# One-pass fp16 quantisation, low halves of the transposed inputs on GpSimd, and the maxima's scaling as a tensor_tensor

## The chip, the cores and the metric

The kernel runs on one core of a Trainium2 chip. The metric is the device time of one execution in microseconds, median of several. The engines are TensorE (PE), VectorE (DVE), ScalarE (ACT), GpSimd (POOL) and SyncE (SP), which issues the DMAs; in rows, PEld is TensorE's weight load. All engines run their own instruction lists and meet through semaphores.

## The reference

One transformer block, fp32, for a batch of 32 rows of 256 tokens with 512 features. It is a cross attention, in which the normalised context is added to the keys and values, and a feed-forward network with quantised weights and activations:

```python
xn, ln = layernorm(ctx, gm, bm), layernorm(layernorm0(x), gl, bl)
q = heads(ln @ Wq) * 8;  k, v = heads(concat([xn, ln]) @ Wkv)      # 8 heads of 64, 512 keys
x = x + tanh(g_xattn) * (softmax(q @ k.T) @ v @ Wout)
# feed-forward: bit_linear rounds each token's activations to 127 / max|.| and weights to -1, 0, 1
h = bit_linear(layernorm0(x), w1)           # 512 -> 2048
h = silu(depthwise_conv1d(h, conv_w, conv_b))   # three taps along the tokens
x = x + tanh(g_ffn) * bit_linear(h, w2)     # 2048 -> 512
```

## The kernel before

The work is a software pipeline over batch rows. Iteration t works on the projections of row t (flag a in the code), the attention of row t - 1 (b), the output projection, second normalisation, first quantisation and half of the first feed-forward product of row t - 2 (c), the rest of row t - 3 (d), and it normalises the inputs of row t + 1 (n). Iterations -1 to 3 and 30 to 34 are written out; between them a hardware loop runs two iterations per turn. In each iteration every engine has an order written out by hand, and it never leaves that order: an instruction that waits holds up everything behind it on its engine.

To keep fp32 accuracy with 16-bit matmuls, each operand is split into a high and a low fp16 half (`_h`, `_l`), and a product takes three matmuls. ACT writes a high half as a copy, and the low half is source minus high half. For the inputs of the projections it goes like this, four times a row (j = 0 to 3: twice context, twice x): PE transposes the normalised input into PSUM, ACT applies the affine part into `zT` (`kv_affine`, L748; two buffers, so that j waits for `kvT_lo` of j - 2), ACT copies it to `kvT_h` (`kv_hi`, L756), and DVE subtracts into `kvT_l` (`kv_lo`, L1002). PE's products `q`, `k` and `v` of the row (L383 to L385) start when all four low halves are there.

The attention works on 8 units a row. For each, PE makes the scores (`sim`, L436), DVE takes minus the maximum (`scores_max`, `nmax`, L972) and scales it to `nbias` (L976), ACT computes the exponentials (`exp`, L714) and their normalisation (L720), PE transposes the probabilities (L448), and ACT and DVE write their halves `pT_h` (L730) and `pT_l` (`probs_lo`, L990). `out_hi` (ACT, L738) and `out_lo` (DVE, L996) do the same for the output of a pair of heads.

In the feed-forward part DVE quantises the normalised row in `first_quant`: two passes over 128x512 multiply by the token's scale and add the magic number 12582912, which rounds (L1051), and one pass over 128x1024 subtracts it and writes bf16 (L1055). PE transposes (`quantised`, L554), ACT copies to bf16 (`quant_copy`, L792), and PE multiplies (`f1`, L570). The products are scaled by DVE (`product`, L1083), then come the three taps of the convolution: the middle one on POOL (`middle_tap`, two instructions for each j, L1328), the outer two on DVE (`taps`, L1090 and L1094, two instructions each), the silu on ACT (L780), the maxima on DVE (`channel_max`, L1103; `second_scale`), the spreading of the scales by PE (`second_scales`, L538) and ACT (`scale_rows`, L786), the scaling on POOL (`hidden_scaled`, four instructions over 128x1024, L1346), and the rounding on DVE (`second_quant`, L1075). `ctx_norm` and `x_norm` (L952) normalise the next row's inputs on DVE.

POOL's list in an iteration is: middle_tap 4 to 7, the power of the second normalisation, hidden_scaled(0), the context's power (L1317, L1319), hidden_scaled(1) to (3), the power of x, middle_tap 0 to 3. Ahead of iteration 1 it also rounds the feed-forward weights (`add_magic` L1299 and `take_magic` L1303 on 128x4096, seven instructions there).

## Time and profile before

| what | value |
|---|---|
| time, median of 3 runs | 2684.8 us (2683.07 to 2688.44) |
| span of the profiled execution | 2674.6 us |
| the span's distance to the median | 10.2 us |
| PE busy | 2334.5 us, 87% |
| DVE busy | 2483.1 us, 93% |
| ACT busy | 1611.3 us, 60% |
| POOL busy | 885.0 us, 33% |
| DMA | 83.60 MB, 31 GB/s in the mean |

The span runs from the first to the last instruction of one profiled execution; its own device time was not recorded apart, so it stands against the median of the three runs. Busy time counts an instruction also while it waits for access to a memory, so a long instruction isn't always a slow one. All starts and ends below are microseconds from the start of the span.

### The profile page before, as it was taken

To read this page: it belongs to the slowest core of one execution; us is meant where nothing else is said; L and a number is where in the kernel's file an instruction comes from. 1 tells how busy PE (TensorE), PEld (TensorE's weight loads), DVE (VectorE), ACT (ScalarE), POOL (GpSimd) and SP (SyncE) were. 2 spreads that over 40 slices of the span, in tenths; PEclk is the share of its full clock that TensorE was granted. 3 is DMA by queue.
4 is the path that set the end of the run, shared out by engine and by line. 5 is a ranking of instruction groups with operands and counts; after the bars stand their busy time and mean duration, and the time that the engine had idled before them with its cause. 6 is when DMAs were issued, how large, how long until landed. Compare 5 with 4: busy or idle time off the path is not lost.

```text
span 2674.6 us, 47958 instructions
## 1 busy us (share of the span) xinstructions
PE 2334.5 (87%) x16200; PEld 1378.6 (52%) x16200; DVE 2483.1 (93%) x4173; ACT 1611.3 (60%) x2922; POOL 885.0 (33%) x847
## 2 busy tenths in 40 slices
PE   5899998988989888999988989898899889899854
PEld 2455555555555555555555555555555555555532
DVE  4779999999999999999999999999998999999997
ACT  5557665566666556666556666556666556666630
POOL 2203243333233333233333324333323333323343
PEclk9899999999999999999999999999999999999986
DMA  6000001000010000000000010000000000000000
GB/s 220 17 33 17 33 33 34 25 10 33 32 34 33 26 18 24 34 33 34 32 18 17 33 34 33 34 24 9 33 33 34 33 25 9 32 32 17 17 16 16
DMA packets 46362, 83.60 MB, mean 31 GB/s; under 512 B 9184, under 2 KB 9184, under 8 KB 45536
## 3 DMA queue, kind: packets, MB, share of 16 engines
q1 hardware_dynamic: 43440, 71.36, 7.8%
q10 hardware_dynamic: 2608, 8.39, 0.8%
q8 instruction: 157, 2.57, 0.4%
q14 instruction: 157, 1.29, 0.2%
HBM read 62.96 MB, written 16.78 MB: 30 GB/s over the span
## 4 chain that ended last, share of the span: by engine, by line
DVE 58%; issue 19%; PE 18%; ACT 2%; DVEq 1%; DMA 0%; SPq 0%; POOL 0%; ACTq 0%; POOLq 0%
DVE nmax L972 8%; DVE amaxc L1103 7%; DVE late L1090 6%; DVE pT_l L990 4%; DVE late L1094 4%; PE gen L579 4%; DVE kv L1008 4%; DVE late L1083 4%; PE gen L383 3%; PE gen L384 3%; PE gen L385 3%; DVE late L1075 2%; PE gen L570 2%; DVE kvT_l L1002 2%; DVE late L1025 2%
## 5 line engine op out<-in xcount | busy, mean ns | idle before, releaser
L1328 POOL TENSOR_SCALAR late<-late,cw,cb 128x256 f32<-128x256 f32 x512 | 447.6, 882 | 728.0 <-DVE late L1083 645.3
L714 ACT ACTIVATE probs<-sim_ps,nbias 128x512 f32<-128x512 f32 x512 | 346.8, 683 | 272.3 <-DVE nbias L976 271.9
L1346 POOL TENSOR_TENSOR late<-late,sc 128x1024 f32<-128x1024 f32 x126 | 313.3, 2510 | 583.4 <-ACT sc L786 583.4
L720 ACT ACTIVATE probs<-probs,rinv 128x512 f32<-128x512 f32 x512 | 340.9, 718 | 47.1 <-DVE rinv L983 47.1
L730 ACT ACTIVATE pT_h<-pT_ps 128x1024 f16<-128x1024 f32 x256 | 260.7, 1018 | 129.0 <-PE pT_ps L448 121.7
L448 PE MATMUL pT_ps<-identf,probs 128*128 128x128 f32 x2048 | 277.3, 279 | 55.8 <-DVE pT_l L990 53.5
L972 DVE TENSOR_REDUCE nmax<-sim_ps 128x2 f32<-128x1024 f32 x256 | 310.2, 1212 | 12.6 <-PE sim_ps L436 12.6
L570 PE MATMUL gen<-xqT,wT 128*128 128x256 bf16 x2048 | 271.3, 277 | 55.5 <-DVE kv L1008 49.2
L990 DVE SCALAR_TENSOR_TENSOR pT_l<-pT_ps,pT_h 128x1024 f16<-128x1024 f32 x256 | 310.8, 1214 | 3.8 <-ACT pT_h L730 3.4
L448 PEld LDWEIGHTS pT_ps<-identf,probs 128*128 128x128 f32 x2048 | 222.7, 141 | 132.5 <-issue 110.3
L1090 DVE SCALAR_TENSOR_TENSOR late<-late,cw 128x256 f32<-128x256 f32 x512 | 228.2, 486 | 36.4 <-issue 26.8
L570 PEld LDWEIGHTS gen<-xqT,wT 128*128 128x128 bf16 x2048 | 198.3, 99 | 112.6 <-DVE kv L1008 58.9
L776 ACT ACTIVATE kv<-gen 128x512 f16<-128x512 f32 x128 | 76.0, 594 | 288.1 <-PE gen L385 288.1
L1094 DVE SCALAR_TENSOR_TENSOR late<-late,cw 128x256 f32<-128x256 f32 x512 | 244.8, 518 | 0.0
L579 PE MATMUL gen<-wT,late 128*128 128x512 bf16 x1024 | 228.9, 382 | 8.0 <-DVE late L1075 8.0
L1103 DVE TENSOR_REDUCE amaxc<-late 128x128 f32<-128x2048 f32 x64 | 232.9, 3642 | 1.1 <-ACT late L780 1.1
L383 PE MATMUL gen<-wkv_h,kvT_h 128*128 128x512 f16 x512 | 219.4, 429 | 5.3 <-DVE kv L1008 3.1
L436 PE MATMUL sim_ps<-kv,q 64*128 64x512 f16 x1536 | 212.4, 383 | 7.9 <-ACT probs L714 7.0
L384 PE MATMUL gen<-wkv_l,kvT_h 128*128 128x512 f16 x512 | 219.1, 428 | 0.0
L385 PE MATMUL gen<-wkv_h,kvT_l 128*128 128x512 f16 x512 | 217.5, 425 | 0.0
L1008 DVE SCALAR_TENSOR_TENSOR kv<-gen,kv 128x512 f16<-128x512 f32 x256 | 174.6, 682 | 36.3 <-ACT kv L776 30.5
L383 PE MATMUL gen<-kvT_h,wkv_h 128*128 128x512 f16 x512 | 195.5, 382 | 3.8 <-DVE q L1008 2.9
(125 smaller groups left out, 4660.7 us busy)
## 6 DMA issues: line engine op xcount, KB each, us to landing
cin<-in_ctx SPq DMA_DIRECT2D x32, 512.0 KB, 3.3
xin<-in_x SPq DMA_DIRECT2D x32, 512.0 KB, 3.8
late<-in_x SPq DMA_DIRECT2D x32, 512.0 KB, 3.5
out<-late SPq DMA_DIRECT2D x64, 256.0 KB, 2.1
late<-in_L_ffn_w ACTq DMA_DIRECT2D x1, 4096.0 KB, 17.7
wT<-in_L_xattn_Wkv SPq DMA_DIRECT2D x1, 2048.0 KB, 12.0
late<-in_L_ffn_w ACTq DMA_DIRECT2D x1, 2048.0 KB, 8.7
wT<-in_L_ffn_w ACTq DMA_DIRECT2D x1, 2048.0 KB, 8.1
```

Source lines behind the costliest of these rows:

```text
L383: nc.tensor.matmul(ps, lh, rh, start=(i == 0), stop=False)
L448: mm = nc.tensor.transpose(pT_ps[:, h, kt, :], probs[:, unit % 2, h, kt * P:(kt + 1) * P], identf[:, :])
L570: mm = nc.tensor.matmul(bank("f1", j)[:, i * S:(i + 1) * S], w1T[:, d, c], xqT[:, d, :], start=(d == 0), stop=(d == DT - 1))
L579: mm = nc.tensor.matmul(bank("f2", j), hq[:, c, j * P:(j + 1) * P], w2T[:, c, :], start=(c == 0), stop=(c == CT - 1))
L714: nc.scalar.activation(probs[:, s % 2, h, :], sim_ps[:, h, :], ACT.Exp, bias=nbias[:, s % 2, h:h + 1], scale=SIM_SC, accum_out=psums[:, s ...
L720: nc.scalar.activation(probs[:, s % 2, h, :], probs[:, s % 2, h, :], ACT.Copy, scale=rinv[:, s % 2, h:h + 1]) \
L972: nc.vector.tensor_reduce(nmax[:, s % 2, :], sim_ps[:, :, :], AX.X, ALU.max, negate=True).then_inc(sig.max_ready, 1)
L990: nc.vector.scalar_tensor_tensor(half[0], pT_ps[:, :, :, :].rearrange("p h k n -> p (h k) n"), P_SC, half[1], ALU.mult, ALU.subtract) \
L1090: nc.vector.scalar_tensor_tensor(y[:, c, :], u[:, j % 4, c % 2, 0:S], cw[:, c, 0:1], y[:, c, :], ALU.mult, ALU.add) \
L1094: nc.vector.scalar_tensor_tensor(y[:, c, :], u[:, j % 4, c % 2, 2:S + 2], cw[:, c, 2:3], y[:, c, :], ALU.mult, ALU.add) \
L1103: nc.vector.tensor_reduce(amaxc[:, r], y[:, :, r].rearrange("p c n -> p n c"), AX.X, ALU.max, apply_absolute_value=True) \
L1328: nc.gpsimd.tensor_scalar(y[:, c, :], u[:, j % 4, c % 2, 1:S + 1], cw[:, c, 1:2], cb[:, c:c + 1], ALU.mult, ALU.add) \
```

## The change

Three edits.

1. The first quantisation takes one pass. x times scale plus 1536 is written as fp16, whose neighbours there are whole numbers, so the write rounds. The values (1409 to 1663) are transposed as fp16, and ACT's copy out of PSUM subtracts 1536 by its bias and writes bf16. L1055 and the semaphore `xq_magic` are gone.
2. `kv_lo` moves from DVE to POOL: (0) and (1) between middle_tap(5) and (6), (2) and (3) between middle_tap(6) and (7).
3. `nbias` is written by a tensor_tensor with a constant tile `simsc` in place of a tensor_scalar with a constant.

```diff
--- before.py
+++ after.py
+SHIFT16 = 1536.0
...
-        identb = sb("identb", [P, P], BF16)
+        identh = sb("identh", [P, P], F16)
+        simsc = sb("simsc", [P, 2])
...
-        xq = sb("xq", [P, TT, D], BF16)
+        xq = sb("xq", [P, TT, D], F16)
...
             def quantised(t):
-                pe.wait_ge(sig.xq_ready, t - 1)
+                pe.wait_ge(sig.xq_ready, TT * (t - 1))
...
-                        mm = nc.tensor.transpose(ps[:, c, tt * P:(tt + 1) * P], xq[:, tt, c * P:(c + 1) * P], identb[:, :])
+                        mm = nc.tensor.transpose(ps[:, c, tt * P:(tt + 1) * P], xq[:, tt, c * P:(c + 1) * P], identh[:, :])
...
-                nc.scalar.activation(xqT[:, :, :].rearrange("p c n -> p (c n)"), bank("xqT", 0).bitcast(BF16), ACT.Copy).then_inc(sig.xqT_ready, 1)
+                nc.scalar.activation(xqT[:, :, :].rearrange("p c n -> p (c n)"), bank("xqT", 0).bitcast(F16), ACT.Copy, bias=-SHIFT16).then_inc(sig.xqT_ready, 1)
...
-                nc.vector.tensor_scalar(nbias[:, s % 2, :], nmax[:, s % 2, :], SIM_SC, None, ALU.mult).then_inc(sig.nbias_ready, 1)
+                nc.vector.tensor_tensor(nbias[:, s % 2, :], nmax[:, s % 2, :], simsc[:, :], ALU.mult).then_inc(sig.nbias_ready, 1)
...
             def first_quant(t):
                 b = t - 2
                 dve.wait_ge(sig.s1_ready, b + 1)
-                for tt in range(TT):
-                    nc.vector.tensor_scalar(x1n[:, tt, :], x1n[:, tt, :], s1[:, tt:tt + 1], MAGIC, ALU.mult, ALU.add).then_inc(sig.xq_magic, 1)
-                dve.wait_ge(sig.xq_magic, TT * (b + 1))
                 if due(b):
                     dve.wait_ge(sig.xqT_psum, b)
-                nc.vector.tensor_scalar(xq[:, :, :], x1n[:, :, :], MAGIC, None, ALU.subtract).then_inc(sig.xq_ready, 1)
+                for tt in range(TT):
+                    nc.vector.tensor_scalar(xq[:, tt, :], x1n[:, tt, :], s1[:, tt:tt + 1], SHIFT16, ALU.mult, ALU.add).then_inc(sig.xq_ready, 1)
...
+            nc.gpsimd.memset(simsc[:, :], SIM_SC).then_inc(sig.identf_ready, 1)
...
+            def kv_lo(t, j):
+                pool.wait_ge(sig.kvT_hi, 4 * t + j + 1)
+                pool.sem_inc(sig.passed, 1)
+                part, tok = j % 2, slice(S * (j // 2), S * (j // 2) + S)
+                nc.gpsimd.tensor_tensor(kvT_l[:, 2 * part:2 * part + 2, tok], zT[:, j % 2, :, :], kvT_h[:, 2 * part:2 * part + 2, tok], ALU.subtract) \
+                    .then_inc(sig.kvT_lo, 1)
...
                 if d:
                     middle_tap(t, 4)
                     middle_tap(t, 5)
+                if a:
+                    kv_lo(t, 0)
+                    kv_lo(t, 1)
+                if d:
                     middle_tap(t, 6)
+                if a:
+                    kv_lo(t, 2)
+                    kv_lo(t, 3)
+                if d:
                     middle_tap(t, 7)
```

The definition and the four calls of `kv_lo` in DVE's list are removed, at j = 0 behind scores_max(1), 1 behind product(6), 2 behind product(7), and 3 behind sums_inverse(2).

## Rows read from the trace of the kernel before

**Rows 1.** The page's first line.
```profile
span 2674.6 us, 47958 instructions
```

**Rows 2.** Busy times, granted clock and DMA in a steady stretch (us).
```profile
600.00:1200.00 600.00, 541.45 (x3798) 319.11 (x3796) 572.86 (x975) 381.25 (x696) 197.23 (x192) 0.97 0.09 30
```

**Rows 3.** One POOL line from 600 us on: durations ns, first and last start.
```profile
L1317 POOL TENSOR_SCALAR nve<-nmv x26: 191/192/192, 634.6 to 2594.0; 128x2 f32<-128x2 f32 x26
```

**Rows 4.** Groups by line, DVE: count, busy us, mean ns, idle before.
```profile
L976 DVE TENSOR_SCALAR nbias<-nmax 128x2 f32<-128x2 f32 x256 | 79.4, 310 | 13.9
L1055 DVE TENSOR_SCALAR xq<-x1n 128x1024 bf16<-128x1024 f32 x32 | 75.7, 2365 | 1.1
```

**Rows 5.** Single lines, DVE: durations ns min/median/max, first and last start.
```profile
L976 DVE TENSOR_SCALAR nbias<-nmax x256: 168/169/2402, 70.2 to 2569.2; 128x2 f32<-128x2 f32 x128
L1090 DVE SCALAR_TENSOR_TENSOR late<-late,cw x512: 459/478/705, 201.4 to 2642.2; 128x256 f32<-128x256 f32 x171
```

**Rows 6.** Timeline, DVE, 731 to 745 us: start, length, instruction, count.
```profile
731.15 0.86 DVE L1051 TENSOR_SCALAR x1n<-x1n,s 128x512 f32<-128x512 f32 x2
732.04 2.75 DVE L1055 TENSOR_SCALAR xq<-x1n 128x1024 bf16<-128x1024 f32 x1
...
736.55 1.40 DVE L976 TENSOR_SCALAR nbias<-nmax 128x2 f32<-128x2 f32 x1
...
739.33 1.47 DVE L1075 TENSOR_SCALAR late<-late 128x1024 bf16<-128x1024 f32 x1
...
744.03 1.10 DVE L952 TENSOR_SCALAR cin<-cin,cmv,crs 128x512 f32<-128x512 f32 x2
```

**Rows 7.** Timeline, POOL, the same stretch.
```profile
731.73 2.51 POOL L1346 TENSOR_TENSOR late<-late,sc 128x1024 f32<-128x1024 f32 x1 [18.72 <-ACT sc L786]
...
735.57 2.35 POOL L1346 TENSOR_TENSOR late<-late,sc 128x1024 f32<-128x1024 f32 x1
...
737.89 5.13 POOL L1346 TENSOR_TENSOR late<-late,sc 128x1024 f32<-128x1024 f32 x2
```

**Rows 8.** Timelines, PE and ACT, the same stretch.
```profile
732.32 0.82 PE L436 MATMUL sim_ps<-kv,q 64*128 64x512 f16 x6
...
734.25 1.02 ACT L730 ACTIVATE pT_h<-pT_ps 128x1024 f16<-128x1024 f32 x1
```

**Rows 9.** Timeline, DVE, 692 to 707 us.
```profile
692.37 0.69 DVE L1002 TENSOR_TENSOR kvT_l<-zT,kvT_h 128x512 f16<-128x512 f32 x1 [0.32 <-issue]
...
694.86 0.40 DVE L996 SCALAR_TENSOR_TENSOR oT_l<-pv_ps,oT_h 128x256 f16<-128x256 f32 x1
...
706.21 0.87 DVE L1090 SCALAR_TENSOR_TENSOR late<-late,cw 128x256 f32<-128x256 f32 x2
```

**Rows 10.** Timelines, ACT, POOL and PE, the same stretch.
```profile
693.91 0.38 ACT L738 ACTIVATE oT_h<-pv_ps 128x256 f16<-128x256 f32 x1
...
700.74 0.63 ACT L756 ACTIVATE kvT_h<-zT 128x512 f16<-128x512 f32 x1
...
694.47 2.24 POOL L1328 TENSOR_SCALAR late<-late,cw,cb 128x256 f32<-128x256 f32 x2 [3.64 <-DVE late L1083]
...
703.94 0.27 PE L383 MATMUL gen<-kvT_h,wq_h 128*128 128x256 f16 x1
```

**Rows 11.** Timelines of all four, iteration 1, 78 to 97 us.
```profile
81.00 3.69 POOL L1299 TENSOR_SCALAR late<-late,wscale 128x4096 f32<-128x4096 f32 x1 [13.35 <-DVE wscale L910]
...
92.86 3.60 POOL L1303 TENSOR_SCALAR late<-late 128x4096 f32<-128x4096 f32 x1
...
81.96 3.27 DVE L1002 TENSOR_TENSOR kvT_l<-zT,kvT_h 128x512 f16<-128x512 f32 x1
...
78.19 1.02 ACT L748 ACTIVATE zT<-gen,affine 128x256 f32<-128x256 f32 x2
...
84.28 0.63 ACT L756 ACTIVATE kvT_h<-zT 128x512 f16<-128x512 f32 x1
...
89.29 0.39 PE L383 MATMUL gen<-kvT_h,wq_h 128*128 128x256 f16 x1 [4.31 <-DVE kvT_l L1002]
```

More of the change, by code:

```diff
@@ L225, in build @@
             d1_ready = sem("d1_ready")
-            xq_magic = sem("xq_magic")
             xq_ready = sem("xq_ready")
@@ L547, in quantised @@
             def quantised(t):
-                pe.wait_ge(sig.xq_ready, t - 1)
+                pe.wait_ge(sig.xq_ready, TT * (t - 1))
                 if free := bank_free(t, "xqT", 0):
                     pe.wait_ge(*free)
-                ps = bank("xqT", 0).bitcast(BF16).rearrange("p (c n) -> p c n", c=DT)
+                ps = bank("xqT", 0).bitcast(F16).rearrange("p (c n) -> p c n", c=DT)
                 for c in range(DT):
                     for tt in range(TT):
-                        mm = nc.tensor.transpose(ps[:, c, tt * P:(tt + 1) * P], xq[:, tt, c * P:(c + 1) * P], identb[:, :])
+                        mm = nc.tensor.transpose(ps[:, c, tt * P:(tt + 1) * P], xq[:, tt, c * P:(c + 1) * P], identh[:, :])
                 mm.then_inc(sig.xqT_psum, 1)
@@ L997, in out_lo @@
                     .then_inc(sig.oT_lo, 1)
-            def kv_lo(t, j):
-                dve.wait_ge(sig.kvT_hi, 4 * t + j + 1)
-                part, tok = j % 2, slice(S * (j // 2), S * (j // 2) + S)
-                nc.vector.tensor_tensor(kvT_l[:, 2 * part:2 * part + 2, tok], zT[:, j % 2, :, :], kvT_h[:, 2 * part:2 * part + 2, tok], ALU.subtract) \
-                    .then_inc(sig.kvT_lo, 1)
             def low(ps, lo, hi, hi_ready, count, done):
@@ L1146, in iteration @@
                     scores_max(t, 1)
-                if a:
-                    kv_lo(t, 0)
                 if b:
@@ L1152, in iteration @@
                     product(t, 6)
-                if a:
-                    kv_lo(t, 1)
                 if b:
@@ L1168, in iteration @@
                     product(t, 7)
-                if a:
-                    kv_lo(t, 2)
                 if d:
@@ L1174, in iteration @@
                     sums_inverse(t, 2)
-                if a:
-                    kv_lo(t, 3)
                 if at(t, 0):
@@ L1289, in _ @@
             nc.gpsimd.memset(halves[:, :], -0.5).then_inc(sig.identf_ready, 1)
-            pool.wait_ge(sig.identf_ready, 3)
+            nc.gpsimd.memset(simsc[:, :], SIM_SC).then_inc(sig.identf_ready, 1)
+            pool.wait_ge(sig.identf_ready, 4)
             nc.gpsimd.affine_select(out=identf[:, :], in_=identf[:, :], compare_op=ALU.not_equal, fill=1.0, base=0,
                                     pattern=[[-1, P]], channel_multiplier=1).then_inc(sig.identf_ready, 1)
-            pool.wait_ge(sig.identf_ready, 4)
-            nc.gpsimd.tensor_copy(identb[:, :], identf[:, :]).then_inc(sig.const_ready, 1)
+            pool.wait_ge(sig.identf_ready, 5)
+            nc.gpsimd.tensor_copy(identh[:, :], identf[:, :]).then_inc(sig.const_ready, 1)
             def add_magic(i):
@@ L1349, in iteration @@
             def iteration(t, par):
-                n, c, d = live(t, -1), live(t, 2), live(t, 3)
+                n, a, c, d = live(t, -1), live(t, 0), live(t, 2), live(t, 3)
                 if d:
```

## The prediction

> **What bounds the kernel now.** The span is 2674.6 us [rows 1]. I first read the sums of a steady stretch of 600 us [rows 2]: DVE 572.86 us busy (95%), PE 541.45 (90%), ACT 64%, GpSimd (POOL) 33%. The kernel is a software pipeline in which every engine walks a hand-written order once per batch row, so next I wanted the period: 26 starts of one instruction that comes once a row lie between 634.6 and 2594.0 [rows 3], 25 intervals, 78.4 us each. PE at 90% of 78.4 has 70.7 us of work: no edit to DVE can win much more than 7.7 us a row. Of DVE's 95% a part is not work. The groups by line and the shortest, median and longest of single lines [rows 4, 5] show it: the fp32 subtraction that ends the first quantisation (L1055) takes 2365 ns in the mean, over three times the 0.55 us that it will turn out to need, and nbias (L976) 169 in the median and 2402 at worst. The timelines of one row say why [rows 6, 7]: L1055 starts at 732.04 while POOL works on L1346 (731.73 for 2.51, so to 734.24) and ends at 734.79, 0.55 after POOL is done. DVE is thus both the bound and partly held by POOL. So I cost the change as a shift of two engines' queues against each other, not as a sum of durations.
>
> **Part 1, quantisation in one pass.** Removed: 32 x L1055, mean 2365 ns, 75.7 us [rows 4]. The two 128x512 passes stay, write fp16 instead of fp32, and I take their 0.86 us as it is [rows 6]; a faster or slower fp16 write is bounded by that same row, since both read fp32. The bias in ACT's copy, the fp16 transposes in place of bf16 ones and the removed semaphore wait I cost at nothing: same count, same shapes, and PE gets xq earlier. If DVE simply closed up, a row would win L1055's slot, 2.7 us, and the 1.2 that nbias is held next (736.55, 1.40 instead of 0.17): 3.9 us. I replay the row instead, with POOL where it is (its start hangs on PE's s2 transposes, not on this part). Both passes begin before 731.73, the second by about 0.15 us, so they slip in. Next comes k_lo, then the maximum of unit 6, which needs PE's scores, done at 733.14 [rows 8]: 1.21 us of reduce, nbias at 734.4, POOL's first L1346 just over. So nbias is not held. Then probs_lo has to wait for ACT's pT_h, done 735.27 [rows 8], and ends about 736.45. Then second_quant(0), a tensor_scalar in SBUF like L1055: POOL's second L1346 runs 735.57 to 737.92, so it is held and ends at 737.92 + 0.55 = 738.47 (before: 740.80). The 3.23 us of work that lie between it and the two passes of ctx_norm (740.80 to 744.03) put these at 741.7, inside POOL's fourth L1346, which ends at 743.0 [rows 7]. They end at 744.0, before at 745.13. Of 3.9 us, **1.1 us** a row are left; the rest is waited for at two later places. Bounds: 3.9 above; below 0.4, if the second pass misses the gap and is itself held until 734.24. 32 rows: 35 us (13 to 125).
>
> **Part 2, kv_lo to POOL.** Removed from DVE: 4 x 0.68 us a row, in slots of 0.60, and 0.32 us of idle before the first [rows 9]: 2.7 us. DVE can't use all of it: out_lo(1) at 694.86 needs ACT's oT_h, done at 694.29 [rows 9, 10], and ACT gets there by work that is not shortened. So DVE is 0.5 us ahead there; the two later kv_lo (1.2) it keeps. 1.7 us a row.
> On POOL a kv_lo is 128x512 with two inputs; no such row. L1346, two inputs at 128x1024, takes 2.35 to 2.51 [rows 7], half is 1.2 us; below, a middle tap, half as wide with one input, takes 1.1 beside DVE's taps, two in 2.24 [rows 10]; above, 2.5 if 16-bit operands cost double. I take 1.2. Order: kv_lo(0) and (1) fit into POOL's idle time before middle_tap(6), which starts at 694.47 and takes 2.24 for its two [rows 10]; (2) follows. kv_lo(3) waits for ACT's kvT_h, ready at 701.37 [rows 10] and 0.5 sooner by DVE's lead: 700.9 to 702.1. Behind it is queued middle_tap(7), two instructions of up to 2 us together, for which taps(7) on DVE waits: done near 704.1, wanted at 706.21 - 1.7 = 704.5 [rows 9]. PE's q and k, which need the fourth kv_lo, come at 703.94 now, some 0.4 sooner then [rows 10]. Both are hidden, by 0.4 us and by 1.4; without that cover each 0.1 us late on POOL is 0.1 us on DVE. ACT needs kv_lo(0) and (1) back before its third and fourth kv_affine, later still. No DMA is issued by any moved step, and POOL's and SP's queues hold none of them up.
> The price lies in the SBUF reads. At 81.96 a kvT_l (two SBUF inputs) meets POOL's L1299 (81.00 for 3.69) and takes 3.27, ending 0.54 after it [rows 11]: a tensor_tensor is held in full. The taps, two SBUF inputs too, meet middle taps all the time and never take over 705 ns for a median of 478 [rows 5]. Moved kv_lo run beside taps(5) and taps(6). I take 0.8 us a row, between 0.1 (as the taps) and 4.8 (four full holds of 1.2): net **0.9 us** a row (1.6 to -3.1; 2.6 if the ACT wait vanished too), x31 rows = 28 us.
> The Trainium skill, "SBUF — State Buffer", Who interferes with whom, says that a DVE instruction with two SBUF inputs and a GpSimd one that reads SBUF exclude each other for the whole instruction. [rows 11] agree; the 705 ns of [rows 5] look milder. By the rule each kv_lo that meets a tap costs up to its 1.2 us, and this part comes to nothing, the second rival below.
>
> **Part 3, nbias as tensor_tensor.** 256 x (310 - 169) ns = 36 us are waits [rows 4, 5]. The new form has two SBUF inputs (nmax, simsc), and [rows 11] show just such an instruction held. So I take 0; bounds 0 and 36 us. The one wait per row that makes up most of it is already gone in part 1's replay.
>
> **Part 4, the start.** At t = 1 POOL's weight work (L1299, L1303) stands in its queue ahead of all kv_lo of that row. It is done at 96.46 [rows 11]. Today DVE does kv_lo(0) at once and ACT runs the third kv_affine (2) at 78.19. Moved, kv_lo(0) ends near 97.4, and ACT's kv_affine(2) waits for it with everything queued behind: normalise, exp(2), kv_affine(3). From kv_affine(2) to the last kvT_h ACT needs 6.7 us (78.19 to 84.91), plus kv_lo(3): PE's q would start near 105.4, not at 89.29 [rows 11]. Less what DVE then no longer loses beside POOL: **+15 us** (10 to 18), once. The new memset is 0.1 us.
>
> **Sum.** 2674.6 us of span stand 10.2 below the median of 2684.8; I keep that distance. -35 - 28 + 15 = -48: **2637 us**. A change below 0.2% (5.4 us) can't be told from none.
>
> **Rivals.**
> 1. *The holds don't come back.* DVE's new rhythm misses POOL's L1346, nbias goes free. For: they have gaps (734.24 to 735.57). Against: four of them in 11.3 us, and DVE has tensor_scalars of the kind that POOL holds all along them. 4.5 us a row x31.5 - 15 = 127: 2558 us.
> 2. *kv_lo on POOL is worth nothing:* each tap that meets it is held in full. 35 - 15 = 20: 2665 us. For: [rows 11]. Against: [rows 5].
> 3. *Slower: POOL's queue holds middle_tap(7).* If a kv_lo takes 2.4 us instead of 1.2, kv_lo(3) ends near 703.3, middle_tap(7) near 705.3, taps(7) waits about 1 us, and taps meet four ops of 2.4 us: 4 us more of holds. Against the 2.8 us of gains before holds (1.1 + 1.7) this is -2.2 a row: 2684.8 + 70 + 15 = 2770; half of it 2725. It decides from about 1.8 us for one kv_lo. For: POOL's conversions from fp16 have no row. Against: the nearest row, L1346, is 2.4 us for four times the middle tap's width.
> 4. *Nothing happens:* the second xq pass starts after POOL (0.15 us of margin) and is held as L1055 was (32 x 0.4 = 13 us left), and kv_lo is worth nothing as in rival 2: 13 - 15, so 2687 us.
>
> **Chances.** Forecast 50% (own range 2605 to 2657), rival 1 17%, rival 2 13%, rival 3 13%, rival 4 7%. Faster 0.80, same 0.07, slower 0.13. Range 2555 to 2685: it reaches just past rival 1 and leaves out rival 3, half of rival 4 and a little beyond rival 1, together under 2 in 10.
>
> **What would show it.** Period between L1317's starts: 76.4 us instead of 78.4 (rival 1: 73.9). No DVE row for the magic subtraction; the xq passes at 0.43 to 0.47 us each. second_quant's first pass (L1075) longer than the 1.47 of [rows 6], ctx_norm's two over 1.1. kvT_l on POOL at 1.2 us. nbias: maximum still over 1 us as tensor_tensor, if only near the start. PE's first q of row 1 about 105, with ACT idle before the third zT. I would be wrong if POOL's kv_lo is far from 1.2 us, if taps grow beyond 600 ns in the mean, or if PE's clock (granted 0.97 in the stretch of [rows 2]) changes with the new rhythm.

## The result

| | median, us | lowest to highest | ratio to before, 95% |
|---|---|---|---|
| before | 2683.94 | 2682.45 to 2688.44 | |
| changed | 2564.44 | 2559.28 to 2570.28 | 0.9551 [0.9532, 0.957] |

The change is worth 119.5 us. I had forecast 47 (2637 us): the direction and the range of 2555 to 2685 hold, the size is off by a factor of 2.5.

### The profile page after: what moved, and what is told of

Its sections match the earlier page's. It is cut to its first block, busy times and chain, and to the rows that moved or that the text cites. A ratio compares the mean times of both kernels' runs of the same rounds, so it can differ in the third digit from the quotient of the medians.

```text
span 2558.6 us, 48172 instructions
## 1 busy us (share of the span) xinstructions
PE 2287.1 (89%) x16200; PEld 1367.3 (53%) x16200; DVE 2346.5 (92%) x4013; ACT 1599.0 (62%) x2922; POOL 992.4 (39%) x976
## 4 chain that ended last, share of the span: by engine, by line
DVE 48%; PE 21%; issue 20%; ACT 8%; DVEq 1%; POOL 1%; DMA 1%; SPq 0%; ACTq 0%; POOLq 0%
DVE nmax L973 7%; DVE late L1083 6%; DVE pT_l L991 4%; PE gen L384 4%; PE gen L385 4%; PE gen L386 4%; DVE late L1068 3%; DVE late L1087 3%; DVE late L1076 3%; PE gen L580 3%; DVE kv L1003 2%; DVE amaxc L1096 2%; ACT probs L721 2%; PE gen L571 2%; DVE cin L953 2%
## 5 line engine op out<-in xcount | busy, mean ns | idle before, releaser
L1314 POOL TENSOR_SCALAR late<-late,cw,cb 128x256 f32<-128x256 f32 x512 | 409.3, 809 | 477.0 <-DVE late L1076 409.1
L1339 POOL TENSOR_TENSOR late<-late,sc 128x1024 f32<-128x1024 f32 x126 | 312.0, 2499 | 556.3 <-ACT sc L787 556.3
L973 DVE TENSOR_REDUCE nmax<-sim_ps 128x2 f32<-128x1024 f32 x256 | 310.2, 1212 | 26.4 <-PE sim_ps L437 26.4
L449 PE MATMUL pT_ps<-identf,probs 128*128 128x128 f32 x2048 | 277.7, 279 | 26.1 <-DVE pT_l L991 23.3
L1083 DVE SCALAR_TENSOR_TENSOR late<-late,cw 128x256 f32<-128x256 f32 x512 | 225.8, 481 | 20.5 <-issue 20.2
L1087 DVE SCALAR_TENSOR_TENSOR late<-late,cw 128x256 f32<-128x256 f32 x512 | 237.5, 504 | 0.0
L777 ACT ACTIVATE kv<-gen 128x512 f16<-128x512 f32 x128 | 76.4, 597 | 248.0 <-PE gen L386 247.4
L1321 POOL TENSOR_TENSOR kvT_l<-zT,kvT_h 128x512 f16<-128x512 f32 x128 | 153.7, 1210 | 194.9 <-ACT kvT_h L757 194.9
L384 PE MATMUL gen<-wkv_h,kvT_h 128*128 128x512 f16 x512 | 206.9, 404 | 14.7 <-DVE late L1118 7.6
L385 PE MATMUL gen<-wkv_l,kvT_h 128*128 128x512 f16 x512 | 206.8, 404 | 0.0
L386 PE MATMUL gen<-wkv_h,kvT_l 128*128 128x512 f16 x512 | 206.2, 403 | 0.0
```

What stands on the lines that cost most here:

```text
L384: nc.tensor.matmul(ps, lh, rh, start=(i == 0), stop=False)
L385: nc.tensor.matmul(ps, lh, rl, start=False, stop=False)
L449: mm = nc.tensor.transpose(pT_ps[:, h, kt, :], probs[:, unit % 2, h, kt * P:(kt + 1) * P], identf[:, :])
L973: nc.vector.tensor_reduce(nmax[:, s % 2, :], sim_ps[:, :, :], AX.X, ALU.max, negate=True).then_inc(sig.max_ready, 1)
L1083: nc.vector.scalar_tensor_tensor(y[:, c, :], u[:, j % 4, c % 2, 0:S], cw[:, c, 0:1], y[:, c, :], ALU.mult, ALU.add) \
L1087: nc.vector.scalar_tensor_tensor(y[:, c, :], u[:, j % 4, c % 2, 2:S + 2], cw[:, c, 2:3], y[:, c, :], ALU.mult, ALU.add) \
```

## The profile after

Line numbers have moved: nmax L973, nbias L977, am L1033, un L1035, xq L1048, second_quant L1068, product L1076, taps L1083 and L1087, kv_lo L1321 on POOL, hidden_scaled L1339, ctx_norm L953. First the page's top line, against [rows 1], and the sums of the steady stretch, against [rows 2].

```profile
span 2558.6 us, 48172 instructions
```

```profile
600.00:1200.00 600.00, 560.58 (x4024) 335.34 (x4023) 573.56 (x996) 394.58 (x728) 241.50 (x241) 0.99 0.09 30
```

DVE is as full as it was (573.6 of 600 us), though it has lost four instructions a row and one long one: the rows follow one another faster, and PE went from 541.5 to 560.6. TensorE's granted clock went from 0.97 to 0.99; what it did is told below. For the period I take the once-a-row POOL instruction from 600 us on, against [rows 3].

```profile
L1303 POOL TENSOR_SCALAR nve<-nmv x26: 192/193/194, 627.2 to 2478.5; 128x2 f32<-128x2 f32 x26
```

(2478.5 - 627.2) / 25 = 74.05 us, before 78.4. I had predicted 76.4. Over all 32 rows of either kernel, before and changed:

```profile
L1317 POOL TENSOR_SCALAR nve<-nmv x32: 191/192/192, 173.5 to 2594.0; 128x2 f32<-128x2 f32 x32
```

```profile
L1303 POOL TENSOR_SCALAR nve<-nmv x32: 192/193/194, 190.6 to 2478.5; 128x2 f32<-128x2 f32 x32
```

The first start is 17.1 us later (predicted +15), and 31 periods have shrunk by 4.28 us each, 132.6 us; the sum is -115.5, as in the spans (-116.0). The changed kernel's profiled execution took 2560.45 us, 1.85 above its span, and for each of the 12 kernels below that distance is 1.7 to 2.0. If it is the same for before, its profiled execution took some 2676.5 us, and the 10.2 us that I had kept between span and median were mostly an execution faster than its median.

One row around the quantisation, DVE, then POOL in the same stretch, against [rows 6] and [rows 7]:

```profile
646.26 0.88 DVE L1048 TENSOR_SCALAR xq<-x1n,s 128x512 f16<-128x512 f32 x2
...
648.30 1.22 DVE L973 TENSOR_REDUCE nmax<-sim_ps 128x2 f32<-128x1024 f32 x1 [0.56 <-PE sim_ps L437]
649.56 0.16 DVE L977 TENSOR_TENSOR nbias<-nmax,simsc 128x2 f32<-128x2 f32 x1
...
650.43 1.23 DVE L991 SCALAR_TENSOR_TENSOR pT_l<-pT_ps,pT_h 128x1024 f16<-128x1024 f32 x1 [0.34 <-ACT pT_h L731]
651.57 1.74 DVE L1068 TENSOR_SCALAR late<-late 128x1024 bf16<-128x1024 f32 x1
...
656.25 2.34 DVE L953 TENSOR_SCALAR cin<-cin,cmv,crs 128x512 f32<-128x512 f32 x2
```

```profile
646.84 2.53 POOL L1339 TENSOR_TENSOR late<-late,sc 128x1024 f32<-128x1024 f32 x1 [18.71 <-ACT sc L787]
...
650.39 7.46 POOL L1339 TENSOR_TENSOR late<-late,sc 128x1024 f32<-128x1024 f32 x3
```

In this row it is the replay of the prediction almost to the tenth: the two xq passes (0.88 for both) slip in before POOL, the maximum waits for PE, nbias is free, probs_lo waits for ACT, second_quant(0) is held for 1.1 us, and ctx_norm for 1.3 behind POOL's last L1339.

So it goes in 16 of the 26 rows of iterations 4 to 29. In the other ten POOL's first L1339 starts earlier, before the short steps by which DVE works out the token's scale, and holds the first of them, `un`, over 128x2, which takes 0.17 us when free. There ctx_norm is not held (0.54 for each pass), nbias takes 0.47 and second_quant(0) 1.46. DVE and POOL in such a row:

```profile
719.42 2.12 DVE L1035 TENSOR_SCALAR un<-am 128x2 f32<-128x2 f32 x1
```

```profile
719.15 2.37 POOL L1339 TENSOR_TENSOR late<-late,sc 128x1024 f32<-128x1024 f32 x1 [17.09 <-ACT sc L787]
```

What goes with the two sorts of rows is TensorE's granted clock. Here are the 14 us that end where `un` starts, twice in before, then in the row above (busy time of PE, PEld, DVE, ACT and POOL, then the clock):

```profile
639.30:653.30 14.00, 10.32 (x49) 4.45 (x47) 13.59 (x20) 4.99 (x11) 0.00 (x0) 0.88 0.01 2
798.80:812.80 14.00, 10.34 (x43) 4.49 (x42) 12.85 (x19) 4.12 (x9) 0.00 (x0) 0.76 0.01 2
```

```profile
705.40:719.40 14.00, 11.63 (x76) 5.98 (x75) 13.88 (x18) 7.93 (x18) 0.25 (x1) 1.00 0.00 0
```

In before the clock was at its half level (1.2 GHz) for a part of this stretch in all 26 rows: the mean is 0.76 in 12 of them and 0.88 in 14. In the changed kernel it is 0.88 in 16 rows, and in ten it stays at the full level (2.4 GHz). These ten are the rows in which `un` is held, and in all 14 kernels of this case `un` is held in the rows at 1.00 and in no other.

DVE needs 2.57 us from the start of x1_norm to the start of the row's maximum (am, L1038 in before) in before's rows at 0.76, 1.71 in those at 0.88 and 1.51 in the changed kernel's at 1.00; and POOL, which hangs on PE, starts its first L1339 2.3 us after the start of that maximum in the changed kernel's rows at 0.88 and 1.0 us after it in those at 1.00.

Ahead of the fall PE had stood idle, waiting for DVE: 3.7 us in the 20 us before `un` in before and in e1_quant, 2.3 in the changed kernel and in e2_kv. It is the moved kv_lo that brings the better clock: e2_kv has 0.88 in 22 rows and 1.00 in four, e1_quant 0.76 in ten and 0.88 in 16. Over iterations 6 to 28 the clock is at half for 5.6 us a row in before and 2.1 in the changed kernel.

The stretch of the moved kv_lo, DVE and POOL, against [rows 9] and [rows 10]:

```profile
611.49 1.04 DVE L1083 SCALAR_TENSOR_TENSOR late<-late,cw 128x256 f32<-128x256 f32 x2
...
616.31 0.87 DVE L1083 SCALAR_TENSOR_TENSOR late<-late,cw 128x256 f32<-128x256 f32 x2
...
617.96 1.20 DVE L973 TENSOR_REDUCE nmax<-sim_ps 128x2 f32<-128x1024 f32 x1
```

```profile
608.18 2.28 POOL L1321 TENSOR_TENSOR kvT_l<-zT,kvT_h 128x512 f16<-128x512 f32 x2
...
612.87 1.47 POOL L1321 TENSOR_TENSOR kvT_l<-zT,kvT_h 128x512 f16<-128x512 f32 x1 [1.00 <-ACT kvT_h L757]
617.91 1.16 POOL L1321 TENSOR_TENSOR kvT_l<-zT,kvT_h 128x512 f16<-128x512 f32 x1 [3.57 <-ACT kvT_h L757]
619.05 1.10 POOL L1314 TENSOR_SCALAR late<-late,cw,cb 128x256 f32<-128x256 f32 x2
```

A kv_lo takes 1.15 us on POOL (I took 1.2). The fourth runs from 617.91 to 619.07, beside DVE's maximum, which reads PSUM and takes its usual 1.20. One pair of taps is a little longer (1.04 for 0.87), but it runs beside POOL's middle_tap(6) (L1314, 610.77 to 611.87) and not beside a kv_lo. The third kv_lo does meet a tap: the second pair of taps(5) had started at 612.46, the kv_lo starts at 612.87, and it is the kv_lo that takes longer, 1.47 for 1.15. So it is throughout: 39 of the 128 kv_lo of the changed kernel meet a tap, each time the tap had started first, and each of the 127 taps over 520 ns runs beside a middle tap.

The start, against [rows 11]:

```profile
95.62 3.61 POOL L1289 TENSOR_SCALAR late<-late 128x4096 f32<-128x4096 f32 x1
99.19 2.26 POOL L1321 TENSOR_TENSOR kvT_l<-zT,kvT_h 128x512 f16<-128x512 f32 x2
102.30 1.15 POOL L1321 TENSOR_TENSOR kvT_l<-zT,kvT_h 128x512 f16<-128x512 f32 x1 [0.84 <-ACT kvT_h L757]
107.34 1.15 POOL L1321 TENSOR_TENSOR kvT_l<-zT,kvT_h 128x512 f16<-128x512 f32 x1 [3.89 <-ACT kvT_h L757]
```

The fourth kv_lo ends at 108.49, where PE's first q starts (108.55, before 89.29, predicted 105). POOL's weight work itself ended at 99.23 here, 2.8 us later than the 96.46 of before.

Where did a row's time go? I cut DVE's timeline at instructions that all kernels have, and took the means of twenty rows of the steady part (us a row):

| stretch on DVE | before | e1_quant | e2_kv | changed | change | predicted |
|---|---|---|---|---|---|---|
| row's maximum (am, just ahead of the scale and the quantisation) to the maximum of unit 7, with second_quant(0), ctx_norm | 19.65 | 18.36 | 19.45 | 18.09 | -1.56 | -1.1 |
| maximum of unit 0 to the context's statistics (the four kv_lo) | 22.12 | 21.90 | 20.10 | 19.98 | -2.14 | -0.9 |
| last result to the maximum of unit 0 (the loop's turn) | 6.69 | 5.69 | 6.54 | 6.04 | -0.65 | none |
| the rest | 31.14 | 30.96 | 30.68 | 30.51 | -0.63 | none |
| row | 79.60 | 76.91 | 76.77 | 74.62 | -4.98 | -2.0 |

(The filling and the last rows, which these means leave out, change less: over all 31 periods it is 4.28. One of the last grows, from 70.9 us to 78.1: all four L1339 run in one go there, 2357.77 to 2367.22, and hold `un`, `d` and both xq passes for 2.15 to 2.57 us each. In e5_turns_before, which has none of the three edits, it is 77.9 in the same way.) The last two lines of the table are a quarter of the gain, and nothing in my sum stood for them.

## The experiments

Each run is compared with runs of before made beside it on the same chip (2686.55 us for e1 to e4, 2692.58 for e5 to e8, 2686.56 for e9 to e12), so ratios compare best across the groups.

| label | what | median | ratio, 95% |
|---|---|---|---|
| e1_quant | before, first edit alone | 2601.62 | 0.9694 [0.9671, 0.9717] |
| e2_kv | before, second edit alone | 2610.67 | 0.9718 [0.9698, 0.9739] |
| e3_nbias | before, third edit alone | 2684.76 | 0.9996 [0.9981, 1.0011] |
| e4_nbias_back | changed, third edit undone | 2562.14 | 0.9536 [0.9517, 0.9554] |
| e5_turns_before | before, 6 turns of the loop for 13 | 2650.35 | 0.9835 [0.9808, 0.9862] |
| e6_turns_after | changed, 6 turns | 2548.56 | 0.9459 [0.9433, 0.9484] |
| e7_kv_twice | changed, each kv_lo twice | 2625.93 | 0.9749 [0.9726, 0.9773] |
| e8_start | changed, row 1's kv_lo earlier on POOL | 2541.22 | 0.9438 [0.9415, 0.9461] |
| e9_order | changed, two steps moved past POOL's work | 2534.69 | 0.9433 [0.9417, 0.9449] |
| e10_order_start | e9 and e8 together | 2515.35 | 0.9362 [0.9347, 0.9378] |
| e11_tail_before | before, work behind the last wait for PE | 2701.11 | 1.0052 [1.0036, 1.0069] |
| e12_best | e10 with 6 turns | 2501.85 | 0.9309 [0.9293, 0.9324] |

### The edits one by one

e1_quant:

```diff
-                    nc.vector.tensor_scalar(x1n[:, tt, :], x1n[:, tt, :], s1[:, tt:tt + 1], MAGIC, ALU.mult, ALU.add).then_inc(sig.xq_magic, 1)
-                nc.vector.tensor_scalar(xq[:, :, :], x1n[:, :, :], MAGIC, None, ALU.subtract).then_inc(sig.xq_ready, 1)
+                    nc.vector.tensor_scalar(xq[:, tt, :], x1n[:, tt, :], s1[:, tt:tt + 1], SHIFT16, ALU.mult, ALU.add).then_inc(sig.xq_ready, 1)
```

> The kernel before with only the quantisation in one pass. Theory A (the replay of the prediction, with its sizes as the trace after shows them): a row wins 1.1 to 1.6 us, since second_quant(0) and ctx_norm are then held beside POOL's L1346; 32 rows make 35 to 51 us, so 2633 to 2649 us. Theory B (most of the surplus of the whole change comes from nbias as a tensor_tensor): the same time here, so this run alone does not speak for it. Theory C (the parts help only together, as waits on PE and ACT end only when DVE leads by both): less than 35 us. If the stage from the row maximum am to nmax of unit 6 shrinks by 2 us or more and ctx_norm's two passes grow past 2 us, the replay's mechanism stands.

-85 us, beyond both ends. By the table above, in its place the edit is worth 1.3 us a row, near the 1.1 of my replay; another 1.0 us a row came in at the loop's turn.

e2_kv:

```diff
-                nc.vector.tensor_tensor(kvT_l[:, 2 * part:2 * part + 2, tok], zT[:, j % 2, :, :], kvT_h[:, 2 * part:2 * part + 2, tok], ALU.subtract) \
+                nc.gpsimd.tensor_tensor(kvT_l[:, 2 * part:2 * part + 2, tok], zT[:, j % 2, :, :], kvT_h[:, 2 * part:2 * part + 2, tok], ALU.subtract) \
```

> The kernel before with only kv_lo moved to POOL. Theory A (kv_lo meets almost no tap, the hold of 0.8 us a row was too high, 2.1 us a row as in the trace after): 31 x 2.1 = 65 less 17 at the start, so about 2636 us. As predicted on record (0.9 us a row, 15 at the start): 2671 us. Theory C (parts help only together): 2660 us or more. The start: GpSimd's first nve 17 us later than before.

-76 us, where theory A had some 48. Its first row starts 18.4 us late (191.9), so the periods win more than that. In its place it is 2.0 us a row of the 2.7 removed.

e3_nbias and e4_nbias_back:

```diff
-nc.vector.tensor_scalar(nbias[:, s % 2, :], nmax[:, s % 2, :], SIM_SC, None, ALU.mult)
+nc.vector.tensor_tensor(nbias[:, s % 2, :], nmax[:, s % 2, :], simsc[:, :], ALU.mult)
```

> The kernel before with only nbias written by a tensor_tensor. As predicted: 0, within 5 us of 2684, and the tensor_tensor is held beside POOL's L1346 as the tensor_scalar was, its longest over 1 us once a row, mean near 300 ns. Theory B (a tensor_tensor on 128x2 is not held, or hardly): mean near 165 ns, and up to 36 us faster, 2648 us.

> The changed kernel with nbias as a tensor_scalar again (the quantisation and kv_lo stay changed). Theory A: nbias is worth nothing, within 5 us of the changed kernel's 2564. Theory B: 20 us or more slower than it, 2584 to 2600 us, with nbias' mean back near 300 ns.

Both say nothing measurable, 0.9996 here and 0.9536 against 0.9551 there, in which the intervals overlap. The fall of the nbias group, from 79.4 us [rows 4] to this in the changed kernel, is the quantisation's doing, since POOL's long instructions are no longer beside it (in e1_quant, with nbias as it was, the group has 50.1 us):

```profile
L977 DVE TENSOR_TENSOR nbias<-nmax,simsc 128x2 f32<-128x2 f32 x256 | 50.7, 198 | 13.8
```

The two edits alone add up to 161 us by the medians, together they give 120; by the spans it is 136 and 116. Half a microsecond a row is lost in the table (2.69 + 2.83 against 4.98), and it is lost at the turn, where e1_quant wins 1.00, e2_kv 0.15 and both together only 0.65.

### What the loop's turn costs

The hardware loop runs two rows a turn. Around the branch of one turn, DVE's timeline of before:

```profile
758.32 0.73 DVE L1125 SCALAR_TENSOR_TENSOR late<-gen,d,late 128x512 f32<-128x512 f32 x1
761.37 0.88 DVE L1090 SCALAR_TENSOR_TENSOR late<-late,cw 128x256 f32<-128x256 f32 x2 [2.32 <-issue]
...
764.96 0.88 DVE L1090 SCALAR_TENSOR_TENSOR late<-late,cw 128x256 f32<-128x256 f32 x2 [1.32 <-POOL late L1328]
```

and PE's:

```profile
744.17 1.05 PE L570 MATMUL gen<-xqT,wT 128*128 128x256 bf16 x8 [1.92 <-DVE kv L1008]
...
750.94 7.08 PE L579 MATMUL gen<-wT,late 128*128 128x512 bf16 x32
```

After `result(1)`, the last instruction of the turn, DVE stands idle for 2.32 us and waits for nothing that the trace shows. A second idle time, 1.32 us, follows five instructions on. The row puts it down to POOL, but the middle tap that these taps need had ended at 756.00. `result(1)` itself had waited for PE's second feed-forward product, which ended at 758.02. In e1_quant the same place looks like this, DVE and PE:

```profile
898.61 0.74 DVE L1123 SCALAR_TENSOR_TENSOR late<-gen,d,late 128x512 f32<-128x512 f32 x1
900.14 0.88 DVE L1088 SCALAR_TENSOR_TENSOR late<-late,cw 128x256 f32<-128x256 f32 x2 [0.79 <-issue]
```

```profile
883.01 1.05 PE L570 MATMUL gen<-xqT,wT 128*128 128x256 bf16 x8 [0.40 <-DVE kv L1008]
...
889.79 7.09 PE L579 MATMUL gen<-wT,late 128*128 128x512 bf16 x32
```

PE was done at 896.88, 1.73 us before `result(1)`, and the idle time is 0.79. From PE's end to the first instruction of the next turn it is 761.37 - 758.02 = 3.35 us in the one and 900.14 - 896.88 = 3.26 in the other. I took this distance in each of the 147 turns of the 14 kernels of this case (before, changed and twelve): 3.02 to 3.76 us in all of them. I read this so: the branch can be issued only once the last wait ahead of it is over, then some 3 us pass until the next turn's first instruction, and the idle time is what DVE has not got queued work for. PE ended early in e1_quant because its wait for DVE's k (1.92 in before) fell to 0.40 with the earlier quantisation. In the changed kernel the twelve turns are of two sorts: 0.57 to 0.81 us of idle time in six, and 2.66 to 2.70 in the six in whose second row POOL holds `un`. The Trainium skill, "Runtime: NRT & Kernel Launch", Instruction fetch mechanics, says that a taken branch whose target isn't among the loaded instructions forces them to be fetched by DMA before the engine goes on; the 3 us agree with such a stall, though no run here shows the fetch itself.

e5_turns_before and e6_turns_after:

```diff
-LOOP0, LOOP1 = 4, B - 2
+LOOP0, LOOP1 = 4, 16
```

> The kernel before with 6 turns of the hardware loop instead of 13 (the other 14 rows are written out). Theory D: VectorE loses time at every turn, in the trace before 2.0 to 2.5 us between the branch's last instruction and the first of the next turn and mostly 1.1 us more a few instructions on, 3.3 together; 7 turns fewer save 23 us: about 2662 us. Rival: VectorE waits at that place for PE or POOL anyway, the loop has no part in it: within 5 us of before.

> The changed kernel with 6 turns instead of 13. Theory D: its turns cost 2.7 us (7 of 12) or 0.7 us (5 of 12) and nothing a few instructions on, 1.9 in the mean; 7 fewer save 13 us: about 2551 us, so the change is worth 10 us less between these two kernels than between the originals. Rival (no cost of the loop): 2564 us.

By the ratios it is 44 us in before and 25 in the changed kernel, with some 7 and 8 us either way, where 23 and 13 were expected. What a turn costs is best read from rows that are in the loop in one kernel and written out in the other. Ten intervals of the once-a-row instruction from iteration 18 on, in before and in e5_turns_before:

```profile
L1317 POOL TENSOR_SCALAR nve<-nmv x11: 191/191/192, 1430.6 to 2229.3; 128x2 f32<-128x2 f32 x11
```

```profile
L1317 POOL TENSOR_SCALAR nve<-nmv x11: 191/191/193, 1430.6 to 2199.9; 128x2 f32<-128x2 f32 x11
```

and in the changed kernel and e6_turns_after:

```profile
L1303 POOL TENSOR_SCALAR nve<-nmv x11: 192/193/194, 1374.4 to 2119.5; 128x2 f32<-128x2 f32 x11
```

```profile
L1303 POOL TENSOR_SCALAR nve<-nmv x11: 191/191/192, 1372.4 to 2109.2; 128x2 f32<-128x2 f32 x11
```

Written out, a row takes 76.9 us without the change and 73.7 with it, in the loop 79.9 and 74.5. So the change is worth 3.2 us a row by itself, and the loop takes 2.9 us a row (5.9 a turn) from before but only 0.8 (1.7 a turn) from the changed kernel. On DVE's timeline before shows 3.0 us of the 5.9 as idle time at the turn; the rest lies in other waits of the same rows. By stretches, in ten written-out rows (iterations 18 to 27) of e5_turns_before and e6_turns_after:

| stretch on DVE | e5_turns_before | e6_turns_after | change | predicted |
|---|---|---|---|---|
| row's maximum (am) to the maximum of unit 7 | 19.33 | 18.19 | -1.14 | -1.1 |
| maximum of unit 0 to the context's statistics | 21.88 | 20.00 | -1.88 | -0.9 |
| last result to the maximum of unit 0 | 5.16 | 5.16 | 0 | none |
| the rest | 30.55 | 30.34 | -0.21 | none |

(The last start of the once-a-row instruction moved less, by 23.3 and 11.6 us: the rows still in the loop took longer in e5_turns_before, and one of its last intervals 77.9 us for 70.9. Theory D of e6_turns_after has seven and five turns of the two sorts and 1.9 us in the mean; it is six and six, and 1.68.)

e11_tail_before puts work between the last wait for PE and the branch:

```diff
-                if b:
-                    probs_lo(t, 7)
                 if d:
                     result(t, 0, par)
-                if b:
-                    out_lo(t, 7)
-                if d:
                     result(t, 1, par)
+                if b:
+                    probs_lo(t, 7)
+                    out_lo(t, 7)
```

> The kernel before with result(0) and result(1) ahead of probs_lo(7) and out_lo(7) on VectorE, so that 2.0 us of work that waits for nothing from TensorE stands between the last wait for TensorE and the loop's branch. Theory A, the idle time after the branch (2.0 to 2.5 us in each of its 12 turns, and 1.1 us more a few instructions on) is the loading of the next turn's instructions, and is hidden only as far as work is still queued when the branch is issued: the idle time behind the branch falls to about 1 us or less in each turn; result(1) then waits some 0.5 to 1.5 us for TensorE's second half in every row, so that the total is only 0 to 25 us below before. Rival: the idle time belongs to the branch as such or to TensorE's progress, and stays at 2.0 to 2.5 us; then the kernel is 0 to 40 us slower than before.

```profile
761.70 0.75 DVE L1125 SCALAR_TENSOR_TENSOR late<-gen,d,late 128x512 f32<-128x512 f32 x1 [1.05 <-PE gen L579]
...
764.68 0.88 DVE L1090 SCALAR_TENSOR_TENSOR late<-late,cw 128x256 f32<-128x256 f32 x2 [0.77 <-issue]
```

The mechanism does what theory A says: the idle time behind the branch falls from 2.17 us to 0.85 in the mean of 12 turns, while 764.68 - 761.66 (the end of PE's product) is 3.02, as in the other kernels. But the kernel got 14.5 us slower, where A had said 0 to 25 faster. Most of it is the wait for PE, in the group of `result` of before and of e11_tail_before:

```profile
L1125 DVE SCALAR_TENSOR_TENSOR late<-gen,d,late 128x512 f32<-128x512 f32 x64 | 47.2, 737 | 16.5 <-PE gen L579 16.5
```

```profile
L1125 DVE SCALAR_TENSOR_TENSOR late<-gen,d,late 128x512 f32<-128x512 f32 x64 | 47.5, 743 | 48.4 <-PE gen L579 48.3
```

That is 31.9 us more of waits over all rows, against 12 x 1.32 = 15.8 us less behind the branch. Two smaller changes stand beside these: the second idle time of the turn grew by 6.3 us in all, and the waits ahead of the copies of k and v fell by 13.0. Work that is queued behind the last wait does hide the stall, but here that wait cost more than it hid.

### What a kv_lo costs beside DVE

e7_kv_twice runs each kv_lo first into a spare tile:

```diff
+                nc.gpsimd.tensor_tensor(kvx[:, :, :], zT[:, j % 2, :, :], kvT_h[:, 2 * part:2 * part + 2, tok], ALU.subtract)
                 nc.gpsimd.tensor_tensor(kvT_l[:, 2 * part:2 * part + 2, tok], zT[:, j % 2, :, :], kvT_h[:, 2 * part:2 * part + 2, tok], ALU.subtract) \
```

> The changed kernel, in which POOL does each kv_lo twice (first into a scratch tile, then as before), so 2.3 us each. The recorded rival 3, full holds of taps and a late middle_tap(7): 5 us a row, 2700 us or more. Theory A (kv_lo costs little, as it falls beside reductions and PSUM reads of VectorE): 1 to 2.5 us a row, 2595 to 2645 us; taps(5) then meet the longer kv_lo, and their mean shows whether they are held for POOL's whole instruction (an L1083 or L1087 row of 1 us or more) or only for a part of it.

+61.5 us against the changed kernel by the medians, 53 by the ratios, within theory A's range. In the traces it is 2.0 us a row ((2544.6 - 194.1) / 31 = 75.8 against 73.8) for 4.6 us more on POOL. Taps held by a kv_lo or its double make 0.8 us a row of it and nbias 1.0. Where they come from, DVE and POOL (L1324 is the added one):

```profile
625.58 1.79 DVE L1084 SCALAR_TENSOR_TENSOR late<-late,cw 128x256 f32<-128x256 f32 x2
...
634.42 0.97 DVE L978 TENSOR_TENSOR nbias<-nmax,simsc 128x2 f32<-128x2 f32 x1
```

```profile
624.63 1.16 POOL L1324 TENSOR_TENSOR kvx<-zT,kvT_h 128x512 f16<-128x512 f32 x1
625.75 1.34 POOL L1325 TENSOR_TENSOR kvT_l<-zT,kvT_h 128x512 f16<-128x512 f32 x1
...
634.22 1.15 POOL L1325 TENSOR_TENSOR kvT_l<-zT,kvT_h 128x512 f16<-128x512 f32 x1
```

The pair of taps that now meets a kv_lo takes 1.79 us where 0.87 is free, and nbias at 634.42 ends with POOL's instruction, at 635.39 for 635.37. The longest tap of this kernel is 1491 ns:

```profile
L1084 DVE SCALAR_TENSOR_TENSOR late<-late,cw x512: 459/474/1491, 223.5 to 2591.8; 128x256 f32<-128x256 f32 x171
```

So a tap can be held for a whole kv_lo, which [rows 5], with 705 ns at worst, had made me doubt. There it only ever met middle taps, which are short themselves (1.10 for two). In the changed kernel a tap is 649 ns at worst, because most kv_lo fall beside maxima, `product` and the copies of k and v, which read PSUM, and the others start behind a tap and wait for it themselves. The rule that I had weighed, of the Trainium skill, "SBUF — State Buffer", Who interferes with whom, is borne out by e7. By the same section of the Trainium skill a DVE instruction with at most one SBUF input isn't held, unless it runs in a mode that takes both ports. The traces agree: probs_lo, one input in SBUF and one in PSUM, takes its usual 1.23 us beside L1339 (650.43), while `un`, a tensor_scalar in SBUF, takes 2.12 for 0.17 (719.42). What decided was who meets whom, and who came first.

### The start, and the holds that came back

e8_start lets row 1's kv_lo go ahead of the rounding of the second pair of weight matrices on POOL:

```diff
-                for i in (1, 2, 3):
-                    add_magic(i)
-                    take_magic(i)
+                add_magic(1)
+                take_magic(1)
...
                     kv_lo(t, 3)
+                if at(t, 1):
+                    for i in (2, 3):
+                        add_magic(i)
+                        take_magic(i)
```

> The changed kernel, in which row 1's four kv_lo stand ahead of the rounding of the second weight matrix on POOL. If the 17 us by which the first nve comes later than before are the kv_lo queued behind the weights, they come back: about 2548 us, first nve near 174 us. Rival: the weights, now later, hold up the transposes of iteration 2, and nothing is won.

-23 us by the medians, -30 by the ratios, where 16 were expected; the first start of the once-a-row instruction goes from 190.6 to 169.8. That is more than the 17.1 that the change had lost there.

e9_order moves the two held steps behind POOL's four L1339:

```diff
-                if d:
-                    second_quant(t, 0)
                 if n:
                     x_moments(t + 1)
...
-                if n:
-                    ctx_norm(t + 1)
                 if c:
                     product(t, 1)
                 if b:
                     probs_lo(t, 6)
+                if d:
+                    second_quant(t, 0)
+                if n:
+                    ctx_norm(t + 1)
```

> The changed kernel with second_quant(0) and ctx_norm moved on VectorE behind product(1) and probs_lo(6), that is past GpSimd's four hidden_scaled, beside which second_quant(0) takes 1.74 us where the free one takes 0.9, and the two context norms up to 2.34 us where the free ones take 0.65. Theory A, VectorE sets the row's time and the held time is real: up to 2.4 us a row come back, less what TensorE's and ScalarE's waits then cost; half of it, times 31 periods, is -40 to -50 us against the changed kernel, some 2515 to 2530. Rival: with TensorE busy 89% of the span the row can't become shorter, the waits for TensorE grow by what the holds gave back, 2560 to 2570.

> The order of e9_order together with the start of e8_start (row 1's kv_lo ahead of the rounding of the second pair of weight matrices on GpSimd). The start was worth 20.8 us at the first group maximum and 23 us in all on the changed kernel. Theory A: about the same on top of e9_order, 2495 to 2510. If the two meet the same bound, TensorE, it is less than 10 us below e9_order.

> The changed kernel with all that the runs point to: the order of e9_order, the start of e8_start, and 6 turns of the hardware loop in place of 13. Theory A: the gains add, less what TensorE takes back: 2480 to 2500. If TensorE is the bound by then, all three of order, start and best lie within 10 us of each other.

e9_order is 29.7 us faster than the changed kernel, short of A's 40 to 50 (2515 to 2530 us) and far from the rival's none. The groups of the changed kernel and of e9_order show both what came back and what it cost:

```profile
L1068 DVE TENSOR_SCALAR late<-late 128x1024 bf16<-128x1024 f32 x128 | 116.2, 929 | 0.0
L953 DVE TENSOR_SCALAR cin<-cin,cmv,crs 128x512 f32<-128x512 f32 x64 | 60.9, 991 | 0.0
```

```profile
L1083 DVE SCALAR_TENSOR_TENSOR late<-late,cw 128x256 f32<-128x256 f32 x512 | 235.4, 500 | 16.3 <-issue 16.0 <-POOL late L1314 0.3
L1068 DVE TENSOR_SCALAR late<-late 128x1024 bf16<-128x1024 f32 x128 | 92.8, 749 | 0.0
L977 DVE TENSOR_TENSOR nbias<-nmax,simsc 128x2 f32<-128x2 f32 x256 | 56.8, 222 | 13.8
L953 DVE TENSOR_SCALAR cin<-cin,cmv,crs 128x512 f32<-128x512 f32 x64 | 37.2, 622 | 0.0
```

-23.4 and -23.7 us, less 6.1 on nbias and 9.6 on the first taps (225.8 in the changed kernel): -31.4. A third of what came back is held again later. e10_order_start takes another 19.3 (expected about the same as alone: it was 23) and ends 5 us above its range, and e12_best 13.5 more; it ends 2 us above the range given for it and is the fastest, 62.6 us below the changed kernel.

## Why the prediction was wrong in size

The readings of what bounds the kernel held: DVE sets the row, with PE close behind. The step that failed is the sum, which had part 2 at less than half of what it is and no term for the loop's turn and the clock.

**Part 2, the term that was most mis-sized.** I gave it 1.7 us a row less 0.8 for holds, 0.9; it is 2.14 in the loop and 1.88 in written-out rows. No tap is held by a kv_lo. Most kv_lo don't run beside taps(5) and taps(6), as I wrote, but beside readers of PSUM, and where one meets a tap the tap came first and the kv_lo waits; that could have been read off from when ACT's kvT_h is ready and what DVE does then. What a kv_lo does hold is nbias, by 0.1 us a row. The 0.5 us that out_lo(1) should have waited for ACT is 0.3, at rinv. And taps(6) are free of middle_tap(7), which the two kv_lo before it now delay: both pairs were 1.02 long and are 0.87.

**A term that the sum did not have: the loop.** The change is worth 3.2 us a row in written-out rows and 5.4 in the same rows inside the loop. 0.65 us a row of the difference is on DVE's timeline at the turn, in two pieces. The idle time behind the branch fell from 2.17 to 1.68 in the mean of 12 turns. The second idle time (1.32 in the rows above) was 0.84 us in the mean of before's 12 turns and is gone in the changed kernel's. The timelines that I read, [rows 6 to 10], lie inside a turn, so I never looked at its edge. The row had given itself away by the `issue` that ends its idle time.

**Another: TensorE's clock.** Of the 0.63 us a row elsewhere, 0.45 lie between x1_norm and the row's maximum (2.10 to 1.65), and there the time goes with the granted clock: 2.57 us at 0.76, 1.7 at 0.88, 1.51 at 1.00. In before the rows with the lower clock are 1.0 us longer as a whole (78.4 for 77.4 in the first rows of the turns). I had named the clock as a sign of being wrong and given it no term. No run changes the clock alone, so how much of the loop's price is the clock's is not shown.

**Part 1** is 1.56 in its place for the 1.1 forecast, and 1.14 in written-out rows. The replay took POOL's start as fixed, and that held in 16 of 26 rows, in which each of its holds and waits is in the trace: there the stretch takes 18.33 us for 19.64, 1.3 less. In the ten rows at full clock POOL starts earlier, holds `un` in place of ctx_norm, and the stretch takes 17.71. So the size was nearly right, and its mechanism in six rows of ten. Its lower bound (0.4) and the full 3.9 are both excluded.

**Part 3** (0) is right; e3 and e4 show it from both sides. **Part 4** is 17.1 us for 15. The distance between span and median was put down wrongly, but moves nothing by itself.

**The rivals.** Rival 1's 2558 us is nearly the time, by luck, as its reason isn't what happened: by it no hold comes back, and second_quant(0) and ctx_norm are held by 1.1 and 1.3 us, which e9_order shows to be worth 30 us. Rival 2 (each tap that meets a kv_lo is held) is shown by e7 for taps that start after the kv_lo, and its time refuted by e2, where 42 of 128 kv_lo meet a tap and each of these starts after the tap. Rival 3 needed a kv_lo of 1.8 us or more; e7, with 2.3 us of POOL for each, is its test: 2625.9 us, slower than the change by 61.5 but not slower than before, so the price of a late POOL was also put too high. Rival 4 is out by e1.

**Still open:** what ends the second stall at the turn. It is there in 9 of 12 turns of before and in all 12 of e11_tail_before, and absent in e1_quant, e2_kv and the changed kernel, whose instructions lie elsewhere in memory; no run separates that from the shorter list of DVE.

## What to carry to other kernels

When an edit makes the bounding engine faster, list what each instruction on its way meets on the other engines at that time, by the operands it reads: the price of moved work is decided by the encounters, and by who comes first in each, not by its length. Compare rows inside and outside a loop before putting a gain down to an edit, and look at TensorE's granted clock where TensorE waits for the bounding engine. Look for idle time that ends in `issue`, at the edges of a loop above all: it belongs to no instruction, and yet an edit far away (here an earlier quantisation, by which PE's last product ended 1.4 us sooner before the branch) can hide or uncover it. 

## What the hardware did that I had not expected

- A turn of the loop costs DVE 3.0 to 3.8 us from the end of its last wait to the first instruction of the next turn (147 turns). With 0.9 to 1.7 us of queued work behind the wait it shows as 0.6 to 1.6 us of idle time, with 0.3 or less as 2.0 to 2.8.
- A DVE instruction over 128x2 that takes 0.17 us (`un`) takes 2.1 when it meets POOL's 128x1024, and a kv_lo on POOL that meets a tap already running takes up to 1.47 us for 1.15.
- TensorE's granted clock was at 0.76 to 0.88 over 14 us of each row of before, behind 3.7 us of waits for DVE, and at 1.00 in ten of 26 rows of the changed kernel, with 2.3 us of waits.
- POOL's subtraction over 128x512, fp32 less fp16 into fp16, takes 1150 ns at best and 1159 in the median, against 0.68 on DVE. That is half of the 2.35 us that [rows 7] show for twice as many elements, all fp32.
- A write of fp16 from fp32 on DVE takes as long as one of fp32: 0.88 for two passes of 128x512, before 0.86.
